# A time-mix and Hadamard FFN layer on one core: one down unit moved into the last up step, weight preparation and set forms one step forward, down units whole in the wide stage

## The chip, the cores and the metric

One NeuronCore of a Trainium2 chip. The metric is the device time of one execution in microseconds, the median of several runs. Engines: PE (TensorE) multiplies, DVE (VectorE), ACT (ScalarE) and POOL (GpSimd) work on tiles, SP (SyncE) issues every DMA. Each engine takes its instructions in the order written for it, and waits on semaphores at the instruction that needs them.

## The reference

The input x has 4 rows of 2048 tokens of 512 channels, f32. With n = layernorm(x):

```
k, v, r = mixes of n with the token before it, by Wk, Wv, Wr (512x512)
wkv     = a recurrence over the tokens of a row, per channel (exponentials, kept stable by a running maximum)
att     = (sigmoid(r) * wkv) @ Wo
hidden  = fwht(silu(n @ W1) * (n @ W3))          # 2048 wide, Walsh-Hadamard transform along it
out     = x + att + hidden @ W2
```

## The kernel before, in words

**Pairs.** The 8192 tokens go through in 8 pairs of 2 x 512 tokens (halves a and b). The Hadamard transform is folded into W2 beforehand. Every f32 product is made of three matmuls of a high and a low part, so weights are stored split (high, low) in u_split (up) and d_split (down), and activations are split by ACT (high) and then DVE (low).

**Up steps.** A pair has 16 up steps j (up_step on every engine). One makes gate and linear part of 128 hidden channels for both halves at once from seven products, the pieces, in the order PIECES = 1, 2, 6, 5, 7, 3, 4; a piece is six matmuls. Three PSUM banks (gamma) and alpha hold the sums: ACT copies pieces 1, 6, 5 and 7 out (copy_sum, u_copied), DVE adds (gate_a_added, b_added, hidden_a, hidden_b). Piece 6 waits for the copy of 1, piece 7 for that of 6, piece 3 for that of 5, piece 4 for that of 7. The weights come through a ring (wring 0 to 2 and wlast) that SP refills during the step: next_units(s, j, i) waits until the pieces that use place i are done, for wlast until the step's last piece is done. The right sides are seven forms, xs_high and xs_low.

**Down units.** The down product of half a has 20 units (ND: 16 hidden tiles, 4 tiles of att), each four quarters of three matmuls into acc, one quarter per 128 tokens (down_a). They are spread over the up steps of the same pair, one unit per step in quarters behind pieces 2, 5, 3 and 4 (LATER_SPREAD_AT), four more behind steps 5, 7, 9 and 11 (LATER_EXTRA_AT). Units 17 (hidden tile 13), 18 and 19 follow after step 15. Their weights use two buffers, vring 0 and 1, so the load of unit i waits for unit i-2 (load_down_a); SP issues it in next_down, the last item but one of its up_step, and that of unit 19 at the start of the next stage. Half b's hidden tiles are stored to DRAM (spilled), loaded again (raw) and used by down_b in the next stage.

**The stage between pairs.** From pair 1 to 6 it is the wide stage: 42 pieces of six wide units make k, v and r of the next pair from three sets of forms (set q serves units 2q and 2q+1), and the quarters of the 20 down_b units lie between the pieces as QUARTERS says, one or two behind each. The forms are made by ACT and DVE step by step (21 steps of two pieces): set_previous (ACT), set_mixed (DVE), form_made (DVE), set_high (ACT), set_low (DVE), at the steps of the WIDE_ tables. ACT also copies the pieces (wide_copy), splits half b's tiles (hidden_b_hi) and DVE makes their low part (hidden_b_lo). Pair 0 has another stage, and pair 7 ends with the 20 down_b units alone, beside the last item of the recurrence (LAST_DOWN_WKV), the residual load and the stores.

**Preparation of the wide weights.** During the up steps of pair 1 the split weights of the six wide units are made, 24 units of preparation, two per step from step 1 to 12 (PREP_FROM). For each group of four (jj) SP loads two raw tiles (load_prep), POOL makes sums (prepare), ACT writes the high part (prep_high) into prepared[unit % 2], POOL the low part (prep_low), and SP stores the place to u_split (store_prep). prep_high waits for its input (prep_loaded or prep_sum) and, from unit 2 on, for the store of the unit two before it, which had the same place (prep_stored); units 0 and 1 wait for the store of pair 0's second output half instead, whose room they use. On SP, prepare(j) is the last part of first_half(s, j), behind next_units(s, j, 0), and stores units 2(j-2) and 2(j-2)+1; on ACT the two prep_high of step j, for units 2(j-1) and 2(j-1)+1, are the last of up_step.

Lines: up_step of SP L719, of PE L1198, of ACT L1463, of DVE L2118; product of PE L1080; prepare of SP L670, store_prep L663, load_prep L654; prep_high L1522; copy_sum L1368; wide_turn of ACT L1616 and wide_step L1637; of DVE L2256 and of SP L773; next_down L713; down_step of SP L732.

```
            def prep_high(unit):
...
                if unit >= 2:
                    act.wait_ge(prep_stored[unit % 2], 16 * (unit // 2))
                else:
                    wait(act, out_stored, 0, 32)
                act.activation(prep_place(unit)[:, 0, :], prep_source(unit), ACT.Copy).then_inc(prep_hi, 1)
```

Of the kernel before, what the change touches and what calls it, by code (L numbers as in the profile page):

```python
# [12 lines left out]
TT = N // P  # L13
FT = H // P
# [34 lines left out]
for step_ in range(2, FT - 1):  # L49
    LATER_SPREAD_AT[step_] = len(LATER_A)  # L50
    LATER_A.append(("w2", step_ - 2))
    if step_ in LATER_WO_AT:
        LATER_EXTRA_AT[step_] = len(LATER_A)
        LATER_A.append(("wo", LATER_WO_AT[step_]))
LATER_A += [("w2", j) for j in range(FT - 3, FT)]
WO_MADE_AT, LATER_WO_MADE_AT = (0, 4, 7, 9), (4, 6, 8, 10)

# [79 lines left out]
FIRST_UP_WKV |= first_stages(5, (36, 37, 39, 40, 42, 43, 45, 46))  # L137
LAST_DOWN_WKV = {1: ((7, 4),), 2: ((7, 5), (7, 8)), 3: ((7, 6),), 4: ((7, 7),)}
FIRST_DOWN_WKV = {2: ((6, 0), (6, 1)), 5: ((6, 3), (6, 4)), 6: ((6, 5),), 7: ((6, 6),),
# [18 lines left out]
MIXED_IN = {0: 0, 1: 2, 3: 6, 5: 4}  # L158
WIDE_PREV_AT = {2: (0, 1), 3: (2, 3), 4: (4, 5), 5: (6, 7)}
WIDE_MIX_AT = {3: (0, 1), 4: (2, 3), 5: (4, 5), 6: (6, 7)}  # L160
WIDE_HIGH_AT = {4: (0,), 5: (1,), 6: (2, 3), 7: (4, 5), 8: (6,)}
WIDE_MADE_AT = {6: (0, 1), 7: (2,)}
WIDE_LOW_AT = {4: (0,), 5: (1,), 7: (2, 3), 8: (4, 5), 9: (6,)}
FIRST_SET_HIGH_AT, FIRST_SET_LOW_AT = {1: (5, 6)}, {1: (4, 5), 2: (6,)}
# [3 lines left out]
WIDE_RECTIFY_AT, WIDE_EXP_AT = 16, 17  # L168
PREP_FROM = 1
QUARTERS = [4, 12]  # L170
for piece_ in range(2, 7 * WIDE_UNITS):
# [14 lines left out]
def build(nc, x, x_t, w_units, vectors, hadamard, out):  # L186
# [15 lines left out]
    with ctx:  # L202
# [202 lines left out]
        def prep_source(unit):  # L405

            jj, i = divmod(unit, 4)
            return {0: raw[0], 1: raw[2], 2: raw[3], 3: raw[1][:, C // 2:]}[i]

        def prep_place(unit):  # L410

            wide = slice(0, C // 2 if unit % 4 == 3 else C)
            return prepared[unit % 2][:, :, wide]
# [74 lines left out]
        def _(sp):  # L488
# [165 lines left out]
            def load_prep(jj):  # L654

                if jj:
                    sp.wait_ge(prep_lo, 4 * jj)
                else:
                    wait(sp, hb_lo, 0, ND)
                for i in range(2):  # L660
                    sp.dma_start(raw[i], w_units["wide"][jj // 2][2 * i + jj % 2]).then_inc(prep_loaded, 16)

            def store_prep(unit):  # L663

                sp.wait_ge(prep_lo, unit + 1)
                place = prep_place(unit).bitcast(f32)
                to = u_split[4 * FT + unit][:, 0:C if unit % 4 == 3 else 2 * C].rearrange("p (a c) -> p a c", a=2)
                sp.dma_start(to, place).then_inc(prep_stored[unit % 2], 16)

            def prepare(j):  # L670

                step = j - 1 - PREP_FROM
                if 0 <= step < 2 * WIDE_UNITS:
                    store_prep(2 * step)
                    store_prep(2 * step + 1)
                if (j - PREP_FROM) % 2 == 0 and 0 <= j - PREP_FROM < 2 * WIDE_UNITS:
                    load_prep((j - PREP_FROM) // 2)

# [53 lines left out]
            def down_step(s, n):  # L732
# [6 lines left out]
                if n == 0 and is_first(s):  # L739
                    store_att_b(s, 1)  # L740
                if is_last(s) and n == 5:
                    store_att_b(s, 3)
                if is_first(s) and n == 9:
                    store_att_b(s, 2)
                if is_last(s):
                    if n == 0:
                        load_down_a(s, ND - 1)
                    if n < 2:
# [19 lines left out]
                if n == 15 and is_first(s):  # L768
                    store_att_b(s, 3)
                if n == 10:  # L770
                    load_residual(s, 1)

            def wide_step(s, m):  # L773

                if m == 0:
                    load_down_a(s, ND - 1)
                    store_hidden_b(s, FT - 1)
                    load_down_b(s, 0)
                    load_down_b(s, 1)
                    load_hidden_b(s, HIDB)  # L780
                    load_down_b(s, 2)
                    load_hidden_b(s, HIDB + 1)
# [255 lines left out]
        def _(pe):  # L1038
# [159 lines left out]
            def up_step(s, j):  # L1198
                i = (SPREAD_AT if is_first(s) else LATER_SPREAD_AT).get(j)
                extra = (EXTRA_AT if is_first(s) else LATER_EXTRA_AT).get(j)  # L1200
                product(s, j, 1)
                product(s, j, 2)
                if i is not None:
                    down_a(s, i, (0,))
                product(s, j, 6)
                product(s, j, 5)
                if i is not None:
                    down_a(s, i, (1,))
                product(s, j, 7)
                product(s, j, 3)  # L1210
                if i is not None:
                    down_a(s, i, (2,))
                product(s, j, 4)
                if i is not None:
                    down_a(s, i, (3,))
                if extra is not None:
                    down_a(s, extra, range(TT))
# [68 lines left out]
            def pair(s):  # L1286
                for j in range(FT):
                    up_step(s, j)
                if not is_first(s):
                    down_a(s, ND - 3, range(TT))  # L1290
                down_a(s, ND - 2, range(TT))
                if is_wide(s + 1):
                    down_a(s, ND - 1, range(TT))
                    for g in range(7 * WIDE_UNITS):
                        wide_product(s, g)
                        for k in range(QUARTERS[g - 1] if g else 0, QUARTERS[g]):
                            down_b(s, k // TT, (k % TT,))
                    return
# [15 lines left out]
        def _(act):  # L1314
# [148 lines left out]
            def up_step(s, j):  # L1463
# [24 lines left out]
                if ended is not None:  # L1488
                    exponential(s, ended, 0)
                if j >= 2:  # L1490
                    wait(act, hb_full, s, j - 1)
# [25 lines left out]
                if not first and j in UP_RECTIFY_AT:  # L1517
                    rectified(s, UP_RECTIFY_AT[j])
                if s == 1 and 0 <= j - PREP_FROM < 2 * WIDE_UNITS:
                    prep_high(2 * (j - PREP_FROM))  # L1520
                    prep_high(2 * (j - PREP_FROM) + 1)
            def prep_high(unit):  # L1522

                jj, i = divmod(unit, 4)
                if i in (0, 3):
                    act.wait_ge(prep_loaded, 32 * (jj + 1))
# [89 lines left out]
            def wide_turn(s):  # L1616

                set_previous(s + 1, 0, 0)
                set_previous(s + 1, 0, 1)
                gate_b_silu(s, FT - 1)  # L1620
                hidden_a_hi(s, ND - 1)
                set_previous(s + 1, 0, 2)
# [6 lines left out]
                wide_copy(s, 0)  # L1629
                hidden_b_hi(s, 1)  # L1630
                set_high(s + 1, 0, 2)
                set_high(s + 1, 0, 3)
                hidden_b_hi(s, 2)
                set_high(s + 1, 0, 4)
# [139 lines left out]
        def _(dve):  # L1774
# [454 lines left out]
            def wide_turn(s):  # L2229
# [17 lines left out]
                hidden_b_lo(s, 1)  # L2247
                form_made(r, 0, 0)
                form_made(r, 0, 1)
                form_made(r, 0, 2)  # L2250
                set_low(r, 0, 2)
                hidden_b_lo(s, 2)
                set_low(r, 0, 3)
                hidden_b_lo(s, 3)

            def wide_step(s, m):  # L2256
# [3 lines left out]
                wide_sums(s, 2 * m - 1)  # L2260
                for i in WIDE_B_AT.get(m, ()):
                    hidden_b_lo(s, i)
                for q in (1, 2):
# [5 lines left out]
                for i in UP_SET_MADE_AT.get(m, ()):  # L2269
                    form_made(r, SETS, i)  # L2270
                for k in FIRST_SET_LOW_AT.get(m, ()):
                    set_low(r, 0, k)
# [134 lines left out]
```

## Time and profile before

| | us |
|---|---|
| median of 3 runs | 2706.76 (2704.29 to 2709.41) |
| the profiled execution, its own time | 2703.27 |
| its span, first to last instruction | 2701.4 |
| mean granted clock of TensorE (1 is 2.4 GHz) | 0.994 |
| PE / DVE / ACT / POOL busy, share of the span | 97% / 83% / 58% / 11% |

The profiled execution lies 3.5 us under the median and 1.0 us under the fastest of the three runs; 1.9 us of it lie outside the span. Busy time of PE counts a pipelined matmul from its start to its modelled end, so overlapping matmuls count once.

### The profile page before, as it was taken

The page shows a single profiled execution, that of the slowest core. Times are in us where ns is not written, and L with a number is a line of the kernel's source. Part 1 is how long each engine was busy: PE and PEld are TensorE (multiplying, and loading weights), DVE is VectorE, ACT ScalarE, POOL GpSimd, SP SyncE. Part 2 cuts the span into 40 slices and gives each one's busy share as a digit, 9 for nine tenths or more (in the row PEclk, how much of TensorE's full clock was granted, in tenths as well). Part 3 has the DMA queues.
Part 4 walks back from the last instruction along what each step waited for, and adds up shares of the span by engine and source line. Part 5 has one row for each costly group of instructions (what it writes and reads, how often), then busy time and mean ns, then how long its engine had stood idle before and what let it go on. Part 6 is the DMA issues. An engine that isn't in the chain of part 4 may idle for free.

```text
span 2701.4 us, 34162 instructions
## 1 busy us (share of the span) xinstructions
PE 2627.9 (97%) x11400; PEld 2142.7 (79%) x11400; DVE 2231.7 (83%) x2858; ACT 1566.0 (58%) x2306; POOL 293.2 (11%) x228
## 2 busy tenths in 40 slices
PE   8999999999999999999999999999999999999998
PEld 5677778778788878888788887888878888788887
DVE  7878978788879888798878989788887988878773
ACT  6766564556565555665656555565566655565551
POOL 3488800231000000000000000000000000000000
PEclk9999999999999999999999999999999999999999
DMA  7788786899768777687776867778776777766676
GB/s 270 272 313 270 280 284 229 313 311 307 246 235 285 241 256 255 223 272 255 232 265 250 277 225 242 267 249 269 229 248 242 280 254 230 254 231 235 224 243 244
DMA packets 250906, 696.24 MB, mean 258 GB/s; under 512 B 32496, under 2 KB 34032, under 8 KB 250224
## 3 DMA queue, kind: packets, MB, share of 16 engines
q1 hardware_dynamic: 250736, 694.06, 75.0%
q8 instruction: 96, 1.57, 0.2%
q14 instruction: 74, 0.61, 0.1%
HBM read 569.65 MB, written 124.31 MB: 257 GB/s over the span
## 4 chain that ended last, share of the span: by engine, by line
PE 82%; DVE 4%; DMA 4%; ACT 4%; issue 3%; POOL 2%; SPq 0%; ACTq 0%; DVEq 0%
PE gamma L1154 15%; PE gamma L1157 15%; PE gamma L1156 15%; PE acc L1164 9%; PE acc L1166 9%; PE acc L1165 9%; PE alpha L1154 2%; PE alpha L1157 2%; PE alpha L1156 2%; ACT xs_high L1565 2%; DMA vring<-d_split 2%; PE gamma L1238 1%; DMA spilled<-step 1%; PE gamma L1239 1%; PE gamma L1240 1%
## 5 line engine op out<-in xcount | busy, mean ns | idle before, releaser
L1154 PE MATMUL gamma<-xs_high,wring 128*128 128x512 f32 x1640 | 643.6, 392 | 23.5 <-ACT step L1368 10.8
L1157 PE MATMUL gamma<-xs_low,wring 128*128 128x512 f32 x1640 | 640.4, 390 | 0.0
L1156 PE MATMUL gamma<-xs_high,wring 128*128 128x512 f32 x1640 | 639.8, 390 | 0.0
L1368 ACT ACTIVATE step<-gamma 128x512 f32<-128x512 f32 x512 | 305.7, 597 | 554.0 <-PE gamma L1157 527.7
L1164 PE MATMUL acc<-vring,hid 128*128 128x512 f32 x1232 | 483.1, 392 | 25.9 <-DMA vring<-d_split 19.1
L1165 PE MATMUL acc<-vring,hid 128*128 128x512 f32 x1232 | 481.5, 391 | 0.0
L1166 PE MATMUL acc<-vring,hid 128*128 128x512 f32 x1232 | 481.3, 391 | 0.0
L1154 PEld LDWEIGHTS gamma<-xs_high,wring 128*128 128x128 f32 x1640 | 308.8, 188 | 102.1 <-issue 28.8
L1157 PEld LDWEIGHTS gamma<-xs_low,wring 128*128 128x128 f32 x1640 | 308.7, 188 | 65.4
L1156 PEld LDWEIGHTS gamma<-xs_high,wring 128*128 128x128 f32 x1640 | 309.0, 188 | 62.7
L1164 PEld LDWEIGHTS acc<-vring,hid 128*128 128x128 f32 x1232 | 232.3, 189 | 81.3 <-issue 23.8
L1166 PEld LDWEIGHTS acc<-vring,hid 128*128 128x128 f32 x1232 | 232.5, 189 | 49.1
L1165 PEld LDWEIGHTS acc<-vring,hid 128*128 128x128 f32 x1232 | 232.5, 189 | 47.8
L2053 DVE TENSOR_TENSOR hid<-raw,hid 128x512 fp32r<-128x512 f32 x160 | 109.6, 686 | 151.3 <-ACT hid L1409 151.3
L2013 DVE RECIPROCAL z<-z 128x512 f32<-128x512 f32 x64 | 214.0, 3344 | 0.0
L957 POOL TENSOR_TENSOR mean_rstd<-var_eps,half 128x4 f32<-128x4 f32 x16 | 23.1, 1442 | 1593.2 <-DVE var_eps L1804 1593.2
L2046 DVE TENSOR_TENSOR hid<-step,hid 128x512 fp32r<-128x512 f32 x128 | 94.0, 735 | 122.2 <-ACT hid L1399 122.2
L2066 DVE TENSOR_TENSOR step<-step,alpha 128x512 f32<-128x512 f32 x128 | 86.0, 672 | 84.4 <-PE alpha L1157 72.7
L1889 DVE TENSOR_TENSOR xs_low<-step,xs_high 128x1024 fp32r<-128x1024 f32 x120 | 144.7, 1219 | 0.3
L1409 ACT ACTIVATE hid<-raw 128x512 fp32r<-128x512 f32 x160 | 99.2, 623 | 71.0 <-DMA raw<-spilled 37.8
L1419 ACT ACTIVATE e<-e 128x1024 f32<-128x1024 f32 x128 | 133.8, 1057 | 0.7
L1593 ACT ACTIVATE kvr<-gamma 128x512 f32<-128x512 f32 x108 | 64.2, 594 | 113.9 <-PE gamma L1157 113.9
(210 smaller groups left out, 4708.1 us busy)
## 6 DMA issues: line engine op xcount, KB each, us to landing
wring<-u_split SPq DMA_DIRECT2D x444, 512.0 KB, 4.5
vring<-d_split SPq DMA_DIRECT2D x288, 512.0 KB, 4.0
raw<-spilled SPq DMA_DIRECT2D x160, 256.0 KB, 4.3
wlast<-u_split SPq DMA_DIRECT2D x148, 256.0 KB, 3.8
spilled<-step SPq DMA_DIRECT2D x128, 256.0 KB, 5.1
u_split<-wring SPq DMA_DIRECT2D x48, 512.0 KB, 4.1
res<-x SPq DMA_DIRECT2D x16, 1024.0 KB, 7.9
out<-res SPq DMA_DIRECT2D x15, 1024.0 KB, 6.8
```

The source lines that it names most:

```text
L1154: pe.matmul(to[:, :], w[:, 0, col], high, start=fresh and kt == 0, stop=False, skip_group_check=True)
L1156: pe.matmul(to[:, :], w[:, 1, col], high, start=False, stop=False, skip_group_check=True)
L1157: last = pe.matmul(to[:, :], w[:, 0, col], low, start=False, stop=kt == 1, skip_group_check=True)
L1164: pe.matmul(acc[tt][:, :], a[:, 0, col], w[:, 0, :], start=first, stop=False)
L1165: pe.matmul(acc[tt][:, :], a[:, 1, col], w[:, 0, :], start=False, stop=False)
L1166: return pe.matmul(acc[tt][:, :], a[:, 0, col], w[:, 1, :], start=False, stop=final)
L1368: act.activation(to, of[:, :], ACT.Copy).then_inc(u_copied, 1)
L1409: act.activation(hid[(i + ND) % SLOTS][:, 0, :], hidb[i % HIDB][:, :], ACT.Copy).then_inc(hb_hi, 1)
L1419: act.activation(of[:, :, :], of[:, :, :], ACT.Exp, scale=-1.0).then_inc(wkv_exp, 1)
L1889: dve.tensor_tensor(xs_low[:, form, :, :], set_source(q, form), xs_high[:, form, :, :].bitcast(f32), ALU.subtract).then_inc(set_lo, 1)
L2013: dve.reciprocal(z[:, 1, :], z[:, 1, :]).then_inc(wkv_out, 1)
L2053: dve.tensor_tensor(m[:, 1, :], hidb[i % HIDB][:, :], m[:, 0, :].bitcast(f32), ALU.subtract).then_inc(hb_lo, 1)
```

## The change

It has four parts. (1) Preparation in pair 1: the order within a group becomes PREP_ORDER = 0, 3, 1, 2 (raw tiles first), the raw loads are issued at even steps 0 to 10, and ACT's two prep_high of an odd step stand ahead of the copy of piece 6. (2) Unit 17 goes into step 15 in two halves behind pieces 2 and 5; the load of unit 19 is then issued by next_down in step 15; on ACT hidden_a_hi of unit 19 goes ahead of gate_b_silu. (3) Wide stage: down_b units whole, each behind the piece behind which its last quarter stood; the WIDE_ tables make the forms of the second and third set a step earlier; DVE's hidden_b_lo go behind the forms' making, and hidden_b_hi/lo(2) of the turn go ahead. (4) Pair 7's last stage: item 7's recurrence two steps later, att's store at n = 9 instead of 5, the residual load at n = 7 instead of 10.

```
+LATER_SPREAD_AT[FT - 1] = len(LATER_A) - 3
...
-LAST_DOWN_WKV = {1: ((7, 4),), 2: ((7, 5), (7, 8)), 3: ((7, 6),), 4: ((7, 7),)}
+LAST_DOWN_WKV = {3: ((7, 4),), 4: ((7, 5), (7, 8)), 5: ((7, 6),), 6: ((7, 7),)}
...
-WIDE_PREV_AT = {2: (0, 1), 3: (2, 3), 4: (4, 5), 5: (6, 7)}
-WIDE_MIX_AT = {3: (0, 1), 4: (2, 3), 5: (4, 5), 6: (6, 7)}
+WIDE_PREV_AT = {2: (0, 1), 3: (2, 3, 4, 5), 4: (6, 7)}
+WIDE_MIX_AT = {3: (0, 1), 4: (2, 3, 4, 5), 5: (6, 7)}
...
-WIDE_MADE_AT = {6: (0, 1), 7: (2,)}
-WIDE_LOW_AT = {4: (0,), 5: (1,), 7: (2, 3), 8: (4, 5), 9: (6,)}
+WIDE_MADE_AT = {5: (0, 1), 6: (2,)}
+WIDE_LOW_AT = {4: (0,), 5: (1,), 6: (2, 3), 7: (4, 5), 8: (6,)}
...
+PREP_ORDER = (0, 3, 1, 2)
...
@@ load_prep, on SP
-                    sp.wait_ge(prep_lo, 4 * jj)
+                    sp.wait_ge(prep_lo, 4 * jj - 2)
+                    sp.wait_ge(prep_sum, 4 * jj)
...
@@ prepare, on SP (the lines with store_prep ahead of it are unchanged)
-                if (j - PREP_FROM) % 2 == 0 and 0 <= j - PREP_FROM < 2 * WIDE_UNITS:
-                    load_prep((j - PREP_FROM) // 2)
+                if j % 2 == 0 and j < 2 * WIDE_UNITS:
+                    load_prep(j // 2)
...
@@ down_step, on SP
-                if is_last(s) and n == 5:
+                if is_last(s) and n == 9:
                     store_att_b(s, 3)
...
-                    if n == 0:
-                        load_down_a(s, ND - 1)
...
-                if n == 10:
+                if n == (7 if is_last(s) else 10):
                     load_residual(s, 1)
...
@@ wide_step, on SP
                 if m == 0:
-                    load_down_a(s, ND - 1)
...
@@ up_step, on PE
+                after = {2: (0,), 5: (1,), 3: (2,), 4: (3,)}
+                if not is_first(s) and j == FT - 1:
+                    after = {2: (0, 1), 5: (2, 3)}
+                for piece in PIECES:
+                    product(s, j, piece)
+                    if i is not None and piece in after:
+                        down_a(s, i, after[piece])
...
@@ pair, on PE
-                if not is_first(s):
-                    down_a(s, ND - 3, range(TT))
...
-                        for k in range(QUARTERS[g - 1] if g else 0, QUARTERS[g]):
-                            down_b(s, k // TT, (k % TT,))
+                        for i in range((QUARTERS[g - 1] if g else 0) // TT, QUARTERS[g] // TT):
+                            down_b(s, i)
...
@@ up_step, on ACT
                 if ended is not None:
                     exponential(s, ended, 0)
+                if s == 1 and j % 2 == 1 and 0 <= j - PREP_FROM < 2 * WIDE_UNITS:
+                    prep_high(2 * (j - PREP_FROM))
+                    prep_high(2 * (j - PREP_FROM) + 1)
                 if j >= 2:
                     wait(act, hb_full, s, j - 1)
                 copy_sum(s, j, 6, u_two[j % 2])
...
-                if s == 1 and 0 <= j - PREP_FROM < 2 * WIDE_UNITS:
+                if s == 1 and j % 2 == 0 and 0 <= j - PREP_FROM < 2 * WIDE_UNITS:
                     prep_high(2 * (j - PREP_FROM))
                     prep_high(2 * (j - PREP_FROM) + 1)
             def prep_high(unit):
 
-                jj, i = divmod(unit, 4)
-                if i in (0, 3):
+                jj = unit // 4
+                if unit % 4 < 2:
                     act.wait_ge(prep_loaded, 32 * (jj + 1))
...
@@ wide_turn, on ACT
+                hidden_a_hi(s, ND - 1)
                 gate_b_silu(s, FT - 1)
-                hidden_a_hi(s, ND - 1)
...
                 hidden_b_hi(s, 1)
+                hidden_b_hi(s, 2)
                 set_high(s + 1, 0, 2)
                 set_high(s + 1, 0, 3)
-                hidden_b_hi(s, 2)
...
@@ wide_turn, on DVE
                 form_made(r, 0, 0)
+                hidden_b_lo(s, 2)
                 form_made(r, 0, 1)
                 form_made(r, 0, 2)
                 set_low(r, 0, 2)
-                hidden_b_lo(s, 2)
...
@@ wide_step, on DVE
-                for i in WIDE_B_AT.get(m, ()):
-                    hidden_b_lo(s, i)
...
                 for i in UP_SET_MADE_AT.get(m, ()):
                     form_made(r, SETS, i)
+                for i in WIDE_B_AT.get(m, ()):
+                    hidden_b_lo(s, i)
```

## Rows read from the trace of the kernel before

**Rows 1.** The page: its head and the busy times of the engines.

```profile
span 2701.4 us, 34162 instructions
...
PE 2627.9 (97%) x11400; PEld 2142.7 (79%) x11400; DVE 2231.7 (83%) x2858; ACT 1566.0 (58%) x2306; POOL 293.2 (11%) x228
```

**Rows 2.** Waits, whole span: who <- releaser: us in total, times, longest.

```profile
PE acc L1164 <- DMA vring<-d_split: 19.1, 11, 3.2
...
PE gamma L1154 <- ACT step L1368: 10.8, 5, 3.7
...
PE gamma L1154 <- ACT xs_high L1565: 4.7, 12, 0.4
...
PE acc L1164 <- ACT hid L1409: 4.7, 5, 2.0
...
PE acc L1164 <- DVE hid L2053: 3.0, 2, 1.5
```

**Rows 3.** Windows: up steps 1 to 12 of pair 1, then of pair 2.

```profile
core 0: us, PE busy (x) PEld busy (x) DVE busy (x) ACT busy (x) POOL busy (x), PEclk, DMA share, GB/s
477.50:644.71 167.21, 158.07 (x685) 128.72 (x684) 135.23 (x181) 100.64 (x149) 50.24 (x49) 0.99 0.92 314
815.61:970.80 155.19, 155.19 (x686) 128.20 (x685) 136.76 (x188) 88.33 (x124) 2.93 (x2) 1.00 0.79 259
```

**Rows 4.** Timeline, step 3 of pair 1: PE, ACT and SP, each in time order.

```profile
504.53 0.39 PE L1154 MATMUL gamma<-xs_high,wring 128*128 128x512 f32 x1
...
511.33 0.39 PE L1154 MATMUL gamma<-xs_high,wring 128*128 128x512 f32 x1
...
506.65 0.62 ACT L1375 ACTIVATE step<-step 128x512 f32<-128x512 f32 x1
509.55 0.60 ACT L1368 ACTIVATE step<-gamma 128x512 f32<-128x512 f32 x1 [2.28 <-PE gamma L1157]
...
508.34 0.42 SPq L668 DMA_DIRECT2D u_split<-prepared  x1
508.81 0.43 SPq L668 DMA_DIRECT2D u_split<-vring  x1
```

**Rows 5.** Source view of L668: landings in steps 3, 7, 9, 11, then all 24.

```profile
DMA to landing us min/median/max: 7.4/7.5/7.6
...
DMA to landing us min/median/max: 7.7/7.8/7.9
...
DMA to landing us min/median/max: 6.1/6.2/6.3
...
DMA to landing us min/median/max: 7.0/7.1/7.3
...
DMA to landing us min/median/max: 4.7/7.2/10.2
```

**Rows 6.** Timeline of ACT, prep_high of step 6 in pair 1.

```profile
560.34 0.64 ACT L1533 ACTIVATE prepared<-raw 128x512 fp32r<-128x512 f32 x1 [2.25 <-DMA u_split<-prepared]
```

**Rows 7.** Timeline, step 1 of pair 1: SP's output store, PE's first of piece 7.

```profile
480.83 0.43 SPq L652 DMA_DIRECT2D out<-res  x1
...
482.94 0.39 PE L1154 MATMUL gamma<-xs_high,wring 128*128 128x512 f32 x1
```

**Rows 8.** Source view of L652, the output store of step 1 in pair 1.

```profile
DMA to landing us min/median/max: 6.6/6.6/6.6
```

**Rows 9.** Timeline of PE, step 2 of pair 1, first of piece 6.

```profile
494.25 0.77 PE L1154 MATMUL gamma<-xs_high,wring 128*128 128x512 f32 x1 [3.67 <-ACT step L1368]
```

**Rows 10.** Windows: step 2 of pair 1.

```profile
487.02:504.53 17.51, 13.84 (x55) 11.05 (x54) 9.86 (x17) 12.52 (x17) 5.97 (x7) 0.90 0.89 328
```

**Rows 11.** The page, DMA issues: KB each, median us from issue to landing.

```profile
vring<-d_split SPq DMA_DIRECT2D x288, 512.0 KB, 4.0
```

**Rows 12.** Timeline of ACT in a wide stage; two set_high lie between.

```profile
1677.14 0.63 ACT L1409 ACTIVATE hid<-raw 128x512 fp32r<-128x512 f32 x1 [2.90 <-PE acc L1166]
...
1679.58 0.57 ACT L1593 ACTIVATE kvr<-gamma 128x512 f32<-128x512 f32 x1
```

**Rows 13.** Source view of L541, step 0 of pair 1: two 512 KB loads.

```profile
DMA to landing us min/median/max: 3.1/3.1/3.1
```

More of the change, by code:

```diff
@@ L405, in prep_source @@
         def prep_source(unit):
-            jj, i = divmod(unit, 4)
-            return {0: raw[0], 1: raw[2], 2: raw[3], 3: raw[1][:, C // 2:]}[i]
+            return {0: raw[0], 1: raw[2], 2: raw[3], 3: raw[1][:, C // 2:]}[PREP_ORDER[unit % 4]]
         def prep_place(unit):
-            wide = slice(0, C // 2 if unit % 4 == 3 else C)
+            wide = slice(0, C // 2 if PREP_ORDER[unit % 4] == 3 else C)
             return prepared[unit % 2][:, :, wide]
@@ L666, in store_prep @@
                 place = prep_place(unit).bitcast(f32)
-                to = u_split[4 * FT + unit][:, 0:C if unit % 4 == 3 else 2 * C].rearrange("p (a c) -> p a c", a=2)
+                jj, i = unit // 4, PREP_ORDER[unit % 4]
+                to = u_split[4 * (FT + jj) + i][:, 0:C if i == 3 else 2 * C].rearrange("p (a c) -> p a c", a=2)
                 sp.dma_start(to, place).then_inc(prep_stored[unit % 2], 16)
@@ L1200, in up_step @@
                 extra = (EXTRA_AT if is_first(s) else LATER_EXTRA_AT).get(j)
[L1201 to L1215, printed above, removed]
+                after = {2: (0,), 5: (1,), 3: (2,), 4: (3,)}
[5 more added lines that the diff above has]
+                        down_a(s, i, after[piece])
                 if extra is not None:
@@ L1522, in prep_high @@
             def prep_high(unit):
-                jj, i = divmod(unit, 4)
-                if i in (0, 3):
+                jj = unit // 4
+                if unit % 4 < 2:
                     act.wait_ge(prep_loaded, 32 * (jj + 1))
```

## The prediction

> **What bounds the kernel now.** I read the head of the profile page first: matmuls fill 97% of the span [rows 1], so the time is the matmul stream plus whatever TensorE (PE) waits for. The change removes no matmul; it can only move waits. Next the list of waits, PE's rows alone [rows 2]: 19.1 us in 11 waits for a down weight, 10.8 us in 5 waits for ScalarE's (ACT's) copy of a partial sum, and about 12 us in many waits under 2 us. Nothing larger is left to win.
>
> Where do they lie? The windows view compares the same twelve up steps (1 to 12) in pair 1 and in pair 2 [rows 3]. The same matmuls take 167.21 us in pair 1 and 155.19 us in pair 2, where PE is never idle. Pair 1 also prepares the split weights of the wide units (POOL busy 50 us, DMA share 0.92 against 0.79); that costs it 12.0 us. So the part of the diff that touches the preparation is read most closely.
>
> The timeline of step 3 of pair 1 [rows 4] gives the scale: 30 matmuls from the first of piece 1 (504.53) to the first of piece 7 (511.33), 0.2267 us each; a piece is 1.36 us, a quarter of a down unit 0.68 us. I call S the start of a step: ACT ends gate_b_silu at S+2.74, piece 7 starts at S+6.80. Between them ACT copies piece 6 (509.55), and piece 7 waits for that copy.
>
> **Part 1, the preparation in pair 1.** Now, ACT's two prep_high stand at the end of every step. The change keeps them there in even steps, but in odd steps (1, 3, 5, 7, 9, 11) puts them ahead of the copy of piece 6. It also loads one step earlier (even steps) and takes the two raw tiles before the two made from sums, so an odd step no longer waits for POOL's sums. That is the gain aimed at: the stalls for ACT's copies in this stretch.
>
> But prep_high waits for more than its input. There are two places, prepared[0] and [1], and unit u may overwrite its place only when the store of unit u-2 has landed (prep_stored). Those stores are issued by SP in the same step: SP's step j first waits for piece 2 of step j (the weight load of the next step), then does first_half, and there stores units 2(j-2) and 2(j-2)+1. The change moves neither. In step 3 they are issued at S+3.81 and S+4.28 [rows 4], after ACT is ready. They land 7.4 to 7.6 us later, in steps 7, 9 and 11 up to 7.9, 6.3 and 7.3 us [rows 5], and step 5's are like step 3's. So ACT, at S+2.74, would sit until S+11.9. That this wait is real the trace shows already: prep_high of step 6, at its end, kept ACT idle for 2.25 us until u_split<-prepared had landed [rows 6].
>
> Behind the waiting prep_high on ACT are the copies of pieces 6, 5 and 7. After the second landing come the rest of prep_high (about 0.4 us), the copy (0.60 us [rows 4]) and 0.2 us allowed for the hand-overs: 1.2 us. Piece 7 of step 3 then starts at S+4.28+7.6+1.2 = S+13.1 instead of S+6.8, 6.3 us late. With the other landings [rows 5], at the same place in the step: 6.3 (step 5), 6.6 (7), 5.0 (9), 6.0 (11); five steps 30.2 us. In step 1 prep_high waits for the store of pair 0's output, issued at 480.83 [rows 7] and landing after 6.6 us [rows 8], at 487.4. Two prep_high and the copy, 1.8 us, make 489.2, against piece 7 at 482.94 now [rows 7]: 6.3 us. Together **36.5 us**.
>
> A long gap costs a second time. Step 2 now holds one gap of 3.67 us [rows 9], yet the step took 17.51 us for 54 matmuls (12.24 us): 1.6 us more than the gap, with a granted clock of 0.90 over the step [rows 10], that is, some matmuls at the 1.2 GHz level instead of 2.4. Six gaps, all longer, at 1.5 us: **9 us**.
>
> Against this stands what goes: the 12.0 us [rows 3]. Steps 2, 4 and 10 lose their waits for the copy, and the late down weights of steps 6, 8 and 12 get time while PE stands still in the step before. So **-12 us**.
>
> The landing time is the unknown. The same 24 stores landed in 4.7 to 10.2 us [rows 5]. At 4.7 us in all five steps the stalls are 2.9 us shorter, 17 us in place of 30; at 10.2 us they are 44. I take today's landings of these very steps: raw loads of 0.5 MB leave the odd steps, the second store grows from 256 to 512 KB, and the backlog of the even step before grows by as much. On SP those loads, two of 256 KB, now stand in even steps behind the stores, ahead of the ring loads for the next step, which have most of a step (12.2 us) until they are used; I cost them at nothing, and if that cover went, at the 1 us or so by which down weights are late today.
>
> The Trainium skill (DMA: Bandwidth & Descriptors, Anatomy of one DMA) gives about 2.0 us plus the bytes at 436 GB/s, by estimate 3.2 us for such a store. The trace has that figure only for an idle queue; by it each odd step would stall 2 us and the sum would come out near nothing. That result is the first rival below.
>
> **Part 2, the tail of the up steps (pairs 1 to 7).** Down unit 17 moves from behind step 15 into it. What PE waits for is the weight of unit 19 (most of the 19.1 us [rows 2]), whose buffer unit 17 frees. It now has one unit (2.72 us) to land in. The freeing comes earlier, but SP issues the load only after the wlast load, which waits for the last piece of step 15: about 0.55 us after the end of the step, and again one unit before it is needed. A load takes 4.0 us in the median [rows 11], so 0.55+4.0-2.72, about 1.9 us, of wait stays in six tails. Only pair 7, where no wlast load is issued, gains over 1 us. The hidden tile of unit 19 has 2.72 us less cover; its hidden_a_hi now goes ahead of gate_b_silu, and it costs nothing while it is ready before the weight, whose wait covers it. I take **-2 us**; bounds -8 (all these waits halve) and +6 (each 1 us longer).
>
> **Part 3, the wide stage (six times).** hidden_b_hi/lo(2) move ahead, which ends the waits of unit 2 (2.7 us for ACT and 3.0 us for DVE [rows 2]). But with whole units pieces 6, 5 and 7 of the first wide unit follow unit 2 without the three quarters (2.04 us) that stood between, so the low form of piece 7 is late next; I keep half: **-3 us**. The 12 waits of 0.4 us for a form at the second and third set [rows 2] should fall, as the forms come a step earlier. In their place: piece 6 now follows pieces 1 and 2 at once, 2.72 us after the unit before, and needs the copy of piece 1. On ACT a hidden tile and two set_high stand before that copy; the same row of four took from 1677.14 to 1680.15 [rows 12], 3.0 us, some 0.25 us after the unit's end. That is 0.55 us late instead of 0.4: **+2 us**. Bounds of both: -6 (no new wait) and +6. SP's and POOL's orders are otherwise as before, and each U(i) weight still has a unit and two pieces to land in.
>
> **Part 4, the last stage.** wkv of item 7 two steps later frees DVE for the residual sums; the residual load, 1 MB, moves from n=10 to n=7 and att's store from 5 to 9. The hidden tile that is 2.0 us late behind the residual load [rows 2] is only another one then: **-2 us**, bounds 0 and -5.
>
> **Sum.** 36.5+9-12-2-3+2-2 = +28.5 us. The profiled execution took 2703.3 us (span 2701.4), 3.5 us under the median of the three runs; on the median 2706.8 us it gives **2735 us**.
>
> **Rivals.**
> (a) Not slower: the stores land in time. A 512 KB transfer on an idle queue lands in 3.1 us [rows 13]. Then piece 7 stalls 1.8 us in five steps (9 us), step 1 keeps 6.3 and one slow stretch, 1.5; 17-12-5 = 0: 2707 us. It decides below about 3.1 us. For it: PE's standstill lets the queue drain. Against: none of the 24 stores did that [rows 5], the queue ahead of them (a ring load, xt) is unchanged, and DMA is nearly full [rows 3]. 5%.
> (b) Faster: prep_high never waits, because the stores are a step old when it comes. Then -12-5: 2690 us. Against it: ACT's idle wait [rows 6] and the order of SP. 5%. That the change does not do what it says comes to the same.
> (c) The wide stage stalls for copies and lows at each second unit, some 1 us at 3 places in six stages: +18, 2753 us. Against: ACT idles 2.90 us before such a tile [rows 12]. 10%.
> The forecast keeps 80%.
>
> **Numbers.** Low end: stores at 4.7 us (30 to 17) and the small parts at their best (-10): 17+6.3+9-12-10 = +10, 2717; high end: 10.2 us, or (c): 44+6.3+9-12, about +48, 2755. Within 0.2% (5.4 us) a measurement of this kernel can't be told from no change. Slower 0.89, same 0.05, faster 0.06.
>
> **What would show it.** In pair 1, odd steps: L1533's new place with ACT idle some 8 us until u_split<-prepared (step 1: out<-res), PE idle 5 to 7 us before piece 7 on the copy L1368 (shifted a few lines), a granted clock below 1 there, and none of it in pairs 2 to 7. In the tails a DMA wait of about 2 us stays; unit 2 no longer waits. If ACT's prep_high shows no idle time in odd steps, part 1 is wrong and with it the sign.

## The result: 2752.1 us, slower, and the profile after

| | before | after |
|---|---|---|
| median (lowest to highest), us | 2705.5 (2702.3 to 2709.4, 4 runs) | 2752.1 (2748.8 to 2754.1, 4 runs) |
| span of the profiled execution, us | 2701.4 | 2746.9 |
| mean granted clock | 0.994 | 0.989 |

The ratio is 1.0170, with a 95% interval from 1.0153 to 1.0188: 46.6 us or 1.7% slower, where +28.5 us were forecast. The span grew by 45.5 us. Head of the page of the changed kernel (compare [rows 1]):

```profile
span 2746.9 us, 34149 instructions
...
PE 2638.2 (96%) x11400; PEld 2150.8 (78%) x11400; DVE 2237.5 (81%) x2858; ACT 1566.4 (57%) x2306; POOL 299.1 (11%) x228
```

The same 11400 matmuls run, in a longer span. Its list of waits, PE's rows (compare [rows 2]; columns: us in total, times, longest):

```profile
PE gamma L1154 <- ACT step L1358: 41.0, 9, 7.2
PE acc L1164 <- DMA vring<-d_split: 26.0, 12, 4.5
PE gamma L1154 <- ACT kvr L1586: 9.0, 17, 0.5
```

The wait for a copy of a partial sum (copy_sum, L1358 now) went from 10.8 to 41.0 us, of which 37.2 are six waits in pair 1 and the rest lies in pair 0; that for a down weight went from 19.1 to 26.0 us. The rows on the forms (4.7 us) and on half b's tiles (4.7 and 3.0 us) are gone, and 9.0 us in 17 waits for a copy of the wide stage are new. The windows of steps 1 to 12 of pair 1, of the same steps of pair 2, and of step 3 of pair 1 (compare [rows 3]):

```profile
475.02:682.92 207.90, 168.99 (x685) 136.66 (x684) 141.07 (x181) 100.26 (x149) 55.61 (x49) 0.91 0.73 250
853.21:1009.98 156.77, 155.59 (x686) 128.11 (x684) 136.77 (x188) 88.66 (x125) 2.93 (x2) 1.00 0.78 256
...
504.95:525.38 20.43, 14.26 (x56) 11.37 (x54) 15.02 (x19) 8.05 (x13) 10.32 (x8) 0.83 0.72 283
```

Pair 1 takes 207.90 us instead of 167.21: 40.7 of the 45.5 us lie here, and every gap of PE in these steps lies in an odd one. Step 3 in the timeline (PE, ACT, SP; compare [rows 4]) and, from step 1, ACT and SP (compare [rows 7]):

```profile
504.95 0.39 PE L1154 MATMUL gamma<-xs_high,wring 128*128 128x512 f32 x1
...
510.85 0.39 PE L1157 MATMUL gamma<-xs_low,wring 128*128 128x512 f32 x1
518.08 0.77 PE L1154 MATMUL gamma<-xs_high,wring 128*128 128x512 f32 x1 [6.17 <-ACT step L1358]
...
515.82 0.63 ACT L1526 ACTIVATE prepared<-raw 128x512 fp32r<-128x512 f32 x1 [6.38 <-DMA u_split<-prepared]
517.04 0.42 ACT L1526 ACTIVATE vring<-raw 128x256 fp32r<-128x256 f32 x1 [0.59 <-DMA u_split<-vring]
517.36 1.06 ACT L1358 ACTIVATE step<-gamma 128x512 f32<-128x512 f32 x2
...
508.76 0.42 SPq L671 DMA_DIRECT2D u_split<-prepared  x1
509.23 0.43 SPq L671 DMA_DIRECT2D u_split<-vring  x1
...
484.73 0.63 ACT L1526 ACTIVATE prepared<-raw 128x512 fp32r<-128x512 f32 x1 [7.02 <-DMA out<-res]
...
478.36 0.43 SPq L653 DMA_DIRECT2D out<-res  x1
```

Read it from SP's rows. The stores are issued at 508.76 and 509.23, in the step that already needs them landed. ACT idles 6.38 us for the first and 0.59 us for the second; then it copies piece 6. PE, past piece 5 (its last matmul starts at 510.85) and one quarter of a down unit, idles 6.17 us for that copy and starts piece 7 at 518.08. The first matmul after the gap takes 0.77 us instead of 0.39. From 518.08 to 521.63 the granted clock is 0.50, the 1.2 GHz level, and over the whole step 0.83. In step 1 the same prep_high waits 7.02 us for the output store.

The source view of L1526, ACT's prep_high (what it waited for; compare [rows 5, 6]):

```profile
  DMA u_split<-prepared: 43.1, 9
  DMA out<-res: 7.0, 1
  DMA u_split<-vring: 3.0, 5
```

Now the tail of the up steps, in pair 2: in the timeline SP, then PE's first matmuls of unit 19, and in the source view of L553 the landing of that load (compare [rows 11]):

```profile
1046.89 0.32 SPq L534 DMA_DIRECT2D wlast<-u_split  x1
1047.26 0.43 SPq L553 DMA_DIRECT2D vring<-d_split  x1
1047.73 0.90 SPq L600 DMA_DIRECT2D raw<-spilled  x2
...
1054.10 0.61 PE L1164 MATMUL acc<-vring,hid 128*128 128x512 f32 x1 [4.52 <-DMA vring<-d_split]
1054.50 0.63 PE L1165 MATMUL acc<-vring,hid 128*128 128x512 f32 x1
```

```profile
DMA to landing us min/median/max: 6.7/6.7/6.7
```

The load is issued 0.56 us after the end of step 15 (unit 18 starts at 1046.70), as foreseen, but takes 6.7 us. In pairs 1 to 6 it takes 4.9, 6.7, 5.3, 4.9, 6.3 and 5.9 us, 5.7 in the mean, and PE waits 2.8, 4.5, 3.1, 2.7, 4.1 and 3.8 us, 20.9 in all against 13.1 before.

Last, the wide stage, pair 2, steps 1 and 8 (ACT, then PE; compare [rows 12]):

```profile
1069.66 0.63 ACT L1399 ACTIVATE hid<-raw 128x512 fp32r<-128x512 f32 x1 [2.09 <-PE acc L1166]
1070.19 2.00 ACT L1558 ACTIVATE xs_high<-step 128x1024 fp32r<-128x1024 f32 x2
1072.09 0.57 ACT L1586 ACTIVATE kvr<-gamma 128x512 f32<-128x512 f32 x1
...
1072.81 0.47 PE L1154 MATMUL gamma<-xs_high,wring 128*128 128x512 f32 x1 [0.53 <-ACT kvr L1586]
...
1103.54 0.47 PE L1154 MATMUL gamma<-xs_high,wring 128*128 128x512 f32 x1 [0.53 <-ACT kvr L1586]
```

A hidden tile waits 2.09 us for a down unit to end, and behind it stand two set_high and then the copy that piece 7 (1072.81) and, at the second set, piece 6 (1103.54) wait for.

### The profile page after: what moved, and what is told of

Read it like the earlier page. It is cut to its first block, busy times and chain, and to the rows that moved or that the text cites. A ratio compares the mean times of both kernels' runs of the same rounds, so it can differ in the third digit from the quotient of the medians.

```text
span 2746.9 us, 34149 instructions
## 1 busy us (share of the span) xinstructions
PE 2638.2 (96%) x11400; PEld 2150.8 (78%) x11400; DVE 2237.5 (81%) x2858; ACT 1566.4 (57%) x2306; POOL 299.1 (11%) x228
## 4 chain that ended last, share of the span: by engine, by line
PE 83%; DMA 6%; ACT 3%; DVE 3%; POOL 2%; issue 2%; SPq 0%; ACTq 0%; DVEq 0%
PE gamma L1154 15%; PE gamma L1157 14%; PE gamma L1156 14%; PE acc L1164 10%; PE acc L1166 10%; PE acc L1165 10%; DMA vring<-d_split 2%; PE alpha L1157 2%; PE alpha L1154 2%; PE alpha L1156 2%; DMA u_split<-vring 1%; DMA u_split<-prepared 1%; ACT xs_high L1558 1%; POOL wring L963 1%; PE gamma L1230 1%
## 5 line engine op out<-in xcount | busy, mean ns | idle before, releaser
L1358 ACT ACTIVATE step<-gamma 128x512 f32<-128x512 f32 x512 | 305.1, 597 | 588.1 <-PE gamma L1157 574.9
L1154 PE MATMUL alpha<-xs_high,wring 128*128 128x512 f32 x328 | 128.1, 391 | 0.0
```

Source lines behind the costliest of these rows:

```text
L1154: pe.matmul(to[:, :], w[:, 0, col], high, start=fresh and kt == 0, stop=False, skip_group_check=True)
L1358: act.activation(to, of[:, :], ACT.Copy).then_inc(u_copied, 1)
```

## The experiments

The theory: an odd step of pair 1 stalls because ACT, ahead of its copy, waits for a store that SP issued in the same step; and the tails are late because unit 19's weight lands later than counted. Each ratio below is to the kernel before, run on the same chip.

**e1_prep_end.** Changed kernel, prep_high of odd steps at the end again.

```diff
-                if s == 1 and j % 2 == 1 and 0 <= j - PREP_FROM < 2 * WIDE_UNITS:
-                    prep_high(2 * (j - PREP_FROM))
-                    prep_high(2 * (j - PREP_FROM) + 1)
...
-                if s == 1 and j % 2 == 0 and 0 <= j - PREP_FROM < 2 * WIDE_UNITS:
+                if s == 1 and 0 <= j - PREP_FROM < 2 * WIDE_UNITS:
```

> The changed kernel with one thing undone: in the odd steps of pair 1 ACT's two prep_high stand at the end of the step again; order within a group and early raw loads stay. Theory (ACT waits mid-step for a store issued a microsecond later): the 52.8 us that the odd steps lost beyond their matmuls fall to 4 to 12 us, so 2704 to 2711 us. Rival (the denser transfers of the new order hold PE up, wherever prep_high stands): above 2735 us, and the even steps of pair 1 show the stalls instead.

2704.8 us, ratio 1.0003 (0.9992 to 1.0013). The theory holds. Its window of steps 1 to 12 of pair 1:

```profile
476.32:636.27 159.95, 156.61 (x686) 127.80 (x684) 140.73 (x181) 100.17 (x149) 56.42 (x49) 1.00 0.95 324
```

In these steps the new order and earlier loads alone bring 7.3 us (167.21 to 159.95), at the clock of 1.00 and a DMA share of 0.95: these denser transfers by themselves leave PE no long gap, the longest is 1.3 us. The move of six pairs of instructions in ACT's queue costs the 48 us between 159.95 and 207.90.

**e2_prep_alone** and **e3_tail_alone.** The kernel before with part 1 alone, and with part 2 alone.

> The kernel before with the preparation part of the change alone. Theory: all of the loss in pair 1 comes with it, +40 us on the kernel before, about 2746 us, with six stalls of 5 to 7 us ahead of piece 7. Rival (the parts need each other, since the tail or the wide stage gives pair 1 other landings): less than +25 us.

2743.4 us, 1.0143 (1.0126 to 1.0160): +38.8 us, as the theory has it.

> The kernel before with the tail part alone: unit 17 in step 15, the load of unit 19 in step 15 behind that of wlast, hidden_a_hi of unit 19 ahead. Theory (the load lands after 5 to 6.7 us instead of 4, and PE waits 2.7 to 4.5 us in six tails): +9 to +12 us, about 2716 us. Rival (the prediction's step, that the load takes 4 us, and the changed kernel's tails are late for another reason, such as the wide stage's new order): 2701 to 2706 us.

2716.8 us, 1.0047 (1.0029 to 1.0065): +12.2 us. The tail is late by itself; its six loads land after 5.4 to 6.8 us.

**e5_wide_last.** The kernel before with parts 3 and 4 alone.

> The kernel before with the parts on the wide stage and on the last stage alone. Theory (read off the places in the trace of the changed kernel): in the wide stage the waits of unit 2 (7.3 us) and of the first piece of the up steps (2.3 us) go, a wait of piece 7 of the first wide unit for the copy of piece 6 (0.7 us in each of six stages) and 0.14 us at each of twelve units come, -3 us; the last stage -4 to -6 us: 2695 to 2700 us. Rival (these gains exist only beside the other two parts, the change in the last stage coming from the earlier load of unit 19 there): within 3 us of the kernel before.

2702.5 us, 0.9984 (0.9973 to 0.9996): -6.8 us by the medians, -4.3 by the ratio. The sign is as the theory has it, the size under its 7 to 9 us, and the interval (-1 to -7 us) does not exclude the rival's 3. The three measurements (e2, e3, e5) add up: 1.43 + 0.47 - 0.16 = 1.74%, against the 1.70% of the whole.

**e6_skip_even.** The core of its edit:

```diff
-                unit = u_split[4 * j + i]
+                unit = u_split[4 * j + (0 if j >= FT and i in (1, 2) else i)]
...
-                    act.wait_ge(prep_stored[unit % 2], 16 * (unit // 2))
+                    act.wait_ge(prep_stored[unit % 2], 16 * (unit // 4))
...
-                if s == 1 and j % 2 == 0 and 0 <= j - PREP_FROM < 2 * WIDE_UNITS:
-                    prep_high(2 * (j - PREP_FROM))
-                    prep_high(2 * (j - PREP_FROM) + 1)
```

> The changed kernel without half of the preparation: the units of the even steps (those made from sums) are left out on ACT, POOL and SP, and their weights are read from the place of a unit that is made, so the output is wrong. prep_high of an odd step stays mid-step, but the store that it waits for is now one step older. Theory (the wait for the store alone is the stall): the stalls of steps 3, 5, 7, 9 and 11 go, about 44.6 us with their slow stretches, and step 1 keeps its 8 us, since it waits for the output store: 2706 to 2711 us. Rival (the place mid-step costs by itself, as two prep_high of 1.1 us delay the copy of piece 6): 1 to 2 us stay in each of the five steps, 2712 to 2718 us.

2710.4 us, 1.0027 (1.0016 to 1.0038). The source view of prep_high shows that the place mid-step costs nothing where the store is a step old:

```profile
L1526 ACT ACTIVATE prepared<-raw x6: 617/619/629, 485.0 to 617.7; 128x512 fp32r<-128x512 f32 x6
...
its engine sat idle before it (us, times) until:
  DMA out<-res: 7.2, 1
```

Only step 1's wait for the output store is left. Steps 3 to 11 lose nothing but 1.5 us at one ring load. This kernel has only half of the stores, but e1, with all of them, has no such stall either; the two together settle the first cause.

**e4_load_first.** Changed kernel, the load of unit 19 ahead of that of wlast.

```diff
+                if j == FT - 1:
+                    next_down(s, j)
                 next_units(s, j, 3)
-                next_down(s, j)
+                if j < FT - 1:
+                    next_down(s, j)
```

> The changed kernel with SP's load of unit 19 in step 15 ahead of that of wlast: it then waits for unit 17 alone, that is, for piece 5 of the step, some 4 us earlier. Theory (the order on SP makes the tails late): the six tails' 30.8 us fall to under 6, so -22 to -28 us against the changed kernel, 2724 to 2730 us. Rival (the landing is slow because of what is queued around it, and the load only queues earlier, or wlast is now late for the first wide unit): -10 us at most.

2740.5 us, 1.0132 (1.0117 to 1.0147): -11.6 us, between the two and nearer the rival. Its list of waits, PE's rows:

```profile
PE acc L1167 <- DMA vring<-d_split: 8.3, 10, 1.1
...
PE acc L1167 <- DVE res L2161: 7.1, 6, 1.2
...
PE gamma L1157 <- DVE xs_low L1885: 6.6, 5, 1.3
```

The weight's waits fall from 26.0 to 8.3 us, but 13.7 us of waits for DVE are new: PE comes earlier to the turn (the change from the up steps to the wide stage), and DVE, busy there without a break, is late. The load was also issued only 0.8 us before the step's end (pair 2), not 4, since a ring load that waits for piece 3 still stood ahead of it. My expectation had overlooked both.

**e8_raw_later** and **e11_wlast_behind.** Why does the load take 5.7 us? Both are e1_prep_end; e8 moves the two loads of half b's tiles (256 KB each) from behind it into the wide stage, e11 also issues wlast (256 KB) behind it.

```diff
@@ e8: up_step, on SP
-                        load_hidden_b(s, i)
+                        if i < 2 or not is_wide(s + 1):
+                            load_hidden_b(s, i)
@@ e8: wide_step, on SP
                     load_down_b(s, 0)
+                    load_hidden_b(s, 2)
+                    load_hidden_b(s, 3)
@@ e11: up_step, on SP
+                if j == FT - 1 and is_wide(s + 1):
+                    wait(sp, u_done, s, 7 * FT)
+                    next_down(s, j)
                 next_units(s, j, 3)
-                next_down(s, j)
+                if not (j == FT - 1 and is_wide(s + 1)):
+                    next_down(s, j)
```

> The kernel e1_prep_end with the two loads of half b's tiles 2 and 3, which SP issues 0.5 and 1 us behind the weight load of unit 19 in step 15, moved into the wide stage behind the load of unit 0. Theory (the weight load takes 4.9 to 6.8 us instead of 4.0 because these loads share the DMA engines with it): it lands after about 4.2 us, and the tails fall by 1 to 2 us each, 2693 to 2699 us. Rival (what is slow lies ahead of it, the ring load and wlast): the landings stay near 5.8 us and the time at 2702 to 2707 us.

2699.0 us, 0.9978 (0.9966 to 0.9990): the six landings are 5.7, 5.2, 5.0, 5.0, 5.1 and 4.7 us, 5.1 in the mean against 5.7 in e1_prep_end. The time is at the theory's edge, the landing less than half as much shorter as it has it (0.55 us instead of 1.5).

> The kernel e8_raw_later with one more step of SP moved: the load of wlast, 256 KB, is issued behind the weight load of unit 19 instead of ahead of it; the weight load still waits for the last piece of step 15, so it is issued some 0.4 us earlier and no more. Theory (what is left of the slow landing, 5.1 us in e8_raw_later against the 4.0 us counted on, is wlast ahead of it in the queue): it lands after 4.2 to 4.5 us, and each of six tails loses 1.0 to 1.3 us less, with the earlier issue: ratio to the kernel before 0.9945 to 0.9955. Rival (the earlier ring load, or the stores, hold it): landings stay at 4.9 us or more, and the tails gain only the 0.4 us of the issue: ratio 0.997.

2691.2 us, 0.9939 (0.9923 to 0.9956); landings 4.7, 4.0, 4.8, 4.2, 4.3 and 4.8 us, 4.5 in the mean. The landings are as the theory has them, the ratio just below its range, which lies inside the interval. So 0.55 us came from taking away the loads issued behind it and 0.65 us from issuing wlast behind instead of ahead (means of six loads in one profile each). The waits that are left are 2.1, 1.5, 2.2, 1.7, 1.8 and 2.3 us. The Trainium skill (DMA: Bandwidth & Descriptors, Anatomy of one DMA) has the DMA engines simply consume their queues and counts the data at 436 GB/s; by estimate 256 KB are 0.60 us. The 0.65 us lie near that, but wlast still stands right behind the load in e11, where it may delay it too; no run here has it out of the way.

**e7_load_behind_17**, **e9_turn**, **e10_copy_first.** From here on for a better kernel, each built on the one before. e7 is e1_prep_end with the load right behind unit 17's last quarter.

```diff
+                if j == FT - 1:
+                    next_down(s, j)
                 next_units(s, j, 2)
                 next_units(s, j, 3)
-                next_down(s, j)
+                if j < FT - 1:
+                    next_down(s, j)
```

> The kernel e1_prep_end (prep_high at the end of every step) with SP's load of unit 19 in step 15 right behind unit 17's last quarter, some 4 us before the end of the step. Theory (with the weight in time DVE's turn is the next bound: in e4_load_first db0 waited 1.4 us for the residual sums and piece 7 of the first wide unit 1.5 us for its low form): the 31.8 us of the six tails go, and about 3.3 us in each of six turns take their place: -10 to -14 us against e1_prep_end, 2691 to 2695 us. Rival (only the weight was late): -25 us or more, below 2680 us.

2690.1 us, 0.9948 (0.9934 to 0.9961), 1 us under the theory's range and far from the rival. No tail waits for the weight of unit 19 any more. In the turn of pair 2 PE waits for DVE's residual sums before down_b's unit 0, and for the copy:

```profile
1005.93 0.65 PE L1167 MATMUL acc<-vring,hid 128*128 128x512 f32 x1 [1.94 <-DVE res L2158]
...
1020.58 0.47 PE L1157 MATMUL gamma<-xs_high,wring 128*128 128x512 f32 x1 [0.53 <-ACT kvr L1586]
```

e9 orders DVE's turn by what PE needs first:

```diff
+                add_residual(s, 0, range(TT))
                 set_mixed(r, 0, 4)
                 set_mixed(r, 0, 5)
-                add_residual(s, 0, range(TT))
+                hidden_b_lo(s, 1)
                 set_mixed(r, 0, 6)
                 set_mixed(r, 0, 7)
-                hidden_b_lo(s, 1)
@@ wide_step, on DVE
-                for i in WIDE_B_AT.get(m, ()):
-                    hidden_b_lo(s, i)
+                if m > 1:
+                    for i in WIDE_B_AT.get(m, ()):
+                        hidden_b_lo(s, i)
                 for k in FIRST_SET_LOW_AT.get(m, ()):
                     set_low(r, 0, k)
+                if m == 1:
+                    for i in WIDE_B_AT.get(m, ()):
+                        hidden_b_lo(s, i)
```

> The kernel e7_load_behind_17 with another order on DVE after step 15: the residual sums ahead of four of the first set's mixes, the low part of half b's tile 1 ahead of the last two mixes, and those of tiles 4 and 5 behind the first set's low forms. Theory (DVE's order in the turn sets what is left): 1 to 1.5 us less in each of six turns, -6 to -9 us against e7_load_behind_17, about 2685 us. Rival (another form is late by as much instead, since DVE has no idle time there): within 3 us of e7_load_behind_17.

2683.6 us, 0.9921 (0.9908 to 0.9935): 6.4 us less than e7, as the theory has it. e10 takes the hidden tile away from ahead of the late copies:

```diff
@@ wide_step, on ACT
-                for i in WIDE_B_AT.get(m, ()):
-                    hidden_b_hi(s, i)
+                if m not in (1, 7, 14):
+                    for i in WIDE_B_AT.get(m, ()):
+                        hidden_b_hi(s, i)
...
                 wide_copy(s, 2 * m)
+                if m in (1, 7, 14):
+                    for i in WIDE_B_AT.get(m, ()):
+                        hidden_b_hi(s, i)
```

> The kernel e9_turn with ACT's high parts of half b's tiles behind the copy in the steps 1, 7 and 14 of the wide stage, in which piece 7 of the first wide unit and piece 6 of the third and fifth wait for a copy. Theory (the hidden tile ahead of the copy in ACT's queue makes the copy late): the 0.69 us at each of the twelve later units go, and at the first unit at most half, since its low form was within 0.1 us as late: -7 to -10 us, 2674 to 2677 us. Rival (the set_high ahead of the copy, or the low forms behind it, are as late): -3 us or less.

2678.5 us, 0.9895 (0.9875 to 0.9916). Against e9's 0.9921 that is 0.26%, 7 us, the lower edge of the theory; but the two were set against different runs of the kernel before and their intervals overlap, so the times alone do not show the gain. The trace does: the waits of piece 6 at the second and third set are gone in all six stages, and over 0.2 us only these are left in pair 2 from unit 18 to the end of the wide stage (the first is down_b's unit 0, which now waits for its weight):

```profile
1005.25 0.47 PE L1167 MATMUL acc<-vring,hid 128*128 128x512 f32 x1 [1.37 <-DMA vring<-d_split]
...
1018.58 0.47 PE L1157 MATMUL gamma<-xs_high,wring 128*128 128x512 f32 x1 [0.49 <-DVE xs_low L1886]
```

This is the fastest of all, 1.05% or 28 us under the kernel before, and it keeps the change's ideas: only prep_high's place and three orders in the queues of SP, DVE and ACT differ.

## Why the prediction came out as it did

**The direction was right and the time lies in the range; the slowdown was 18 us larger than the forecast.** Against their terms of the sum, the tail cost 14 us more (+12.2 in e3 against -2) and part 1 7 us more (+40.7 against +33.5), while parts 3 and 4 gave 4 us more (-6.8 in e5 against -3). That the sum still fell into the range owes something to the wide bounds of the store landings, since the tail alone passed its own bound.

*Part 1, stalls for the store.* Right in mechanism and size. Forecast were 6.3, 6.3, 6.3, 6.6, 5.0 and 6.0 us for steps 1 to 11; PE's gaps before piece 7 are 5.66, 6.17, 6.29, 7.16, 5.23 and 6.65 us, 37.2 in all against 36.5. The single steps are off by up to 0.7 us either way, so the sum agrees better than its terms. e6 shows that the wait, not the place, is the price. Taking the landings of those very steps from before was the good choice: in these five steps the stores of the changed kernel land after 6.5 to 9.1 us, against 6.1 to 7.9 before. The Trainium skill (DMA: Bandwidth & Descriptors, Anatomy of one DMA), in a fit made on transfers that GpSimd issues, gives 3.2 us for 512 KB by estimate. SP issues the stores here, into a queue with other transfers, and the measurement decides against that figure. Two readings were loose, without weight in the sum: three of the five waits for a copy [rows 2], 5.4 us, lie in pair 0 and not in this stretch, and step 10 has no such wait, only 0.13 us of idle time.

*The slow clock after the gaps.* Mis-sized: 9 us forecast. Steps 1 to 12 lost 52.8 us against their 684 matmuls of 0.2267 us, of which 37.2 are those gaps and 1.8 one late ring load in step 7. Some 13.5 of the rest lie right behind the six gaps, 1.8 to 2.7 us each and 2.2 in the mean instead of 1.5. The row of 3.67 us [rows 9] was the nearest one. The length of a gap does not settle the price: the longest, 7.16 us, cost 1.9, and that of 5.66 us cost 2.5.

*The 12 us that go.* Right: the even steps have no stall. Part 1 in sum: +40.7 against +33.5.

*Part 2, the tail.* This is the step that failed: -2 us forecast, bounds -8 and +6, and e3 measured +12.2. "A load takes 4.0 us in the median" was the error. The time of issue was right (0.55 us after the step's end), but the median of 288 loads is not this load: it follows wlast and has two loads behind it, and lands after 5.7 us. The trace of the kernel before already had the unit 19 loads of these six tails at 4.1 to 5.2 us, 4.6 in the mean, issued 2.7 us behind wlast (pair 2) and with the two loads ahead of them; part 1 took the landings of its very steps, part 2 did not. e8 and e11 give back 1.2 of the 1.7 us; the last 0.5 is not explained. In the changed kernel's trace the six waits grew by 7.8 us, and the matmuls behind them, at the slower clock, lost 3.6 more than before.

*Part 3, the wide stage.* The sum is about right: -1 forecast; in the trace the 7.3 us of unit 2 and 2.4 us at the first piece of the up steps go, 4.7 us at the first unit and 1.7 us at the others come, -3.3. One of its two mechanisms was half wrong. The copy of piece 1 with a hidden tile and two set_high ahead of it is 0.53 us late, as worked out, and e10 shows that the tile ahead of it is enough to decide. But at the first unit not the low form of piece 7 was late next, as the prediction said, but the copy of piece 6, for the same reason as the other; the low form was nearly as late, since e10, with the copy out of the way, still waits 0.49 us for it.

*Part 4, the last stage.* Too small: -2 forecast. What the last 480 matmuls of pair 7 lose beyond 0.2267 us each fell from 8.7 to 5.5 us in e5, within the bounds, and to 3.2 us in the changed kernel, where unit 19's load comes earlier as well (0.77 us of wait instead of 2.12, the one tail that gained). The wait of 1.98 us for a hidden tile is one of 0.98 in e5 and gone in the changed kernel.

*The rivals.* (a) and (b) fell: no store landed early. (c) named 2753 us, and the time is 2752, but for another reason: e5, with the wide stage changed, is faster than before. A matching total does not confirm a mechanism.

*Open:* unit 8's weight is 0.6 to 1.2 us late in pairs 2 to 4 of the changed kernel. It was on time in e1_prep_end and late again in some later kernels; no run was made for it.

## What to carry to other kernels

Before moving an instruction earlier in a queue, list every semaphore that it waits on, and find where in the other queue the event is issued: a wait that cost nothing at the end of a step cost PE 5 to 7 us, most of a DMA landing, in the middle of it. Price a transfer by its neighbours in the queue, not by the median of its kind. And when a late transfer is brought forward, ask which engine was hiding behind it; here the early load brought 15 us (e7), and DVE's order had to change for 6 more (e9).

## What the runs showed of the hardware

A load of 512 KB that lands after 4.0 us in the median took 5.7 us with 256 KB issued 0.4 us ahead of it and twice 256 KB from 0.5 us behind it, and 4.5 us with the 256 KB right behind it and the others later: what is queued behind a transfer delayed it too, by 0.55 us in e8. And a wait can cost PE more than its length: after 4.52 us the matmuls of unit 19 follow each other by 0.43 us (1054.50 onwards, granted clock 0.50) where they need 0.2267. The length of the wait did not settle this in the tails: behind the 2.10 us of pair 2 in the kernel before, the next 12 matmuls lost 1.7 us, behind the 2.66 us of pair 4 in the changed kernel 0.1.
